# Routed expert block: gate and b2 operands padded with zeros to 128 rows, start products regrouped, a reciprocal cut in four

### What does this kernel compute?

```python
mod = (silu(c) @ wmod).reshape(4, 6, 1, -1)
sa, ca, ga, sb, cb, gb = (mod[:, i] for i in range(6))   # ga, gb kept away from zero: |.| >= 0.25
h = layernorm(x) * (1 + ca) + sa
x = x + ga * attention(h)            # in segments of 32 tokens, plus attention over segment heads
h = layernorm(x) * (1 + cb) + sb
gate = softmax(h @ gate_w + gate_b); top_g, top_i = top_k(gate, 2)
y = relu(einsum('bteh', h, w1) + b1) @ w2 + b2          # per expert
return x + gb * sum(top_g * y[top_i])
```

### What does the change do?

The b2 blocks and the transposed gates get 128 rows in place of 32, the added rows zero; a second memset clears the gates. All x2 products come first, then all b2 products, with the waits moved accordingly. The reciprocal of gb is made per batch, in the relu steps 16 to 19, where one instruction in step 16 made all of it.

```diff
@@ -106,7 +106,7 @@
         w1_sb, w2_sb = sb("w1_sb", [P, E, H]), sb("w2_sb", [P, E, HC, P])
         b1_rows = sb("b1_rows", [E * HC, P])
         b1_cols = sb("b1_cols", [P, E * HC])
-        b2_blocks = sb("b2_blocks", [TPB * E, TPB, P])
+        b2_blocks = sb("b2_blocks", [P, TPB, P])
 
         x_all = sb("x_all", [P, B, TPB, P])
         x2 = sb("x2", [P, B, TPB, P])
@@ -141,7 +141,7 @@
         slot = [sb(f"slot{b}", [P, TPB, TOP_K], U32) for b in range(B)]
         hotg = ring("hotg", 2, [P, TPB, TOP_K, E])
         dense = [sb(f"dense{b}", [P, TPB, E]) for b in range(B)]
-        denseT = sb("denseT", [TPB * E, B, P])
+        denseT = sb("denseT", [P, B, P])
         inv_gb = sb("inv_gb", [P, B, P])
 
         nt, cend, cst, rel, left, taken = (sb(n, [1, E]) for n in ("nt", "cend", "cst", "rel", "left", "taken"))
@@ -383,6 +383,7 @@
                     ).then_inc(rows_out[b][t // 2 if b in (1, 2) else 0], 16)
 
             nc.gpsimd.memset(b2_blocks[:], 0.0).then_inc(S["b2_zero"], 1)
+            nc.gpsimd.memset(denseT[:], 0.0).then_inc(S["b2_zero"], 1)
             pairs = [(t, k) for h in range(2) for k in range(TOP_K) for t in (2 * h, 2 * h + 1)]
             for i in range(1, B + 2):
 
@@ -747,23 +748,25 @@
                     mm = nc.tensor.transpose(BT[1][0:TPB * E, b * P:(b + 1) * P], dense[b][:].rearrange("p t e -> p (t e)"), ident[:])
                 mm.then_inc(S["gT_psum"], 1)
 
-            def start_sum(c):
+            def add_base(c):
+
+                b, half = parts[c]
+                pe.wait_ge(S["base_ok"], b + 1)
+                if c == 2:
+                    pe.wait_ge(S["gT_ok"], 1)
+                if c == 3:
+                    pe.wait_ge(S["xtT_ok"], TILES)
+                if c >= 6:
+                    pe.wait_ge(S["y_ok"], TILES - 1 + (c - 6))
+                product(SUM[c], ident[:], x2[:, b, half].rearrange("p t d -> p (t d)"), last=False)
+
+            def add_b2(c):
 
                 b, half = parts[c]
                 if c == 0:
                     pe.wait_ge(S["gT_ok"], 1)
                     pe.wait_ge(b2_in, 16 * TPB)
-                if c == 3:
-                    pe.wait_ge(S["xtT_ok"], TILES)
-                if c >= 6:
-                    pe.wait_ge(S["y_ok"], TILES - 1 + (c - 6))
-                product(SUM[c], denseT[:, b], b2_blocks[:, half].rearrange("g t d -> g (t d)"), last=False)
-
-            def add_base(c):
-
-                b, half = parts[c]
-                pe.wait_ge(S["base_ok"], b + 1)
-                product(SUM[c], ident[:], x2[:, b, half].rearrange("p t d -> p (t d)"), first=False, last=False)
+                product(SUM[c], denseT[:, b], b2_blocks[:, half].rearrange("g t d -> g (t d)"), first=False, last=False)
 
             def sum_picks(c):
 
@@ -878,8 +881,9 @@
                     gates_transposed()
             second(TILES - 1)
             for c in range(len(parts)):
-                start_sum(c)
                 add_base(c)
+            for c in range(len(parts)):
+                add_b2(c)
             for c in range(len(parts)):
                 sum_picks(c)
 
@@ -1218,13 +1222,14 @@
                 if j == 15:
 
                     dve.wait_ge(S["gT_psum"], 1)
-                    nc.vector.tensor_copy(denseT[:].rearrange("g b p -> g (b p)"), BT[1][0:TPB * E, :]).then_inc(S["gT_ok"], 1)
-                if j == 16:
-                    nc.vector.reciprocal(inv_gb[:], modB[:, :, GB]).then_inc(S["inv_ok"], 1)
+                    dve.wait_ge(S["b2_zero"], 2)
+                    nc.vector.tensor_copy(denseT[0:TPB * E].rearrange("g b p -> g (b p)"), BT[1][0:TPB * E, :]).then_inc(S["gT_ok"], 1)
+                if 16 <= j < 16 + B:
+                    b = j - 16
+                    nc.vector.reciprocal(inv_gb[:, b], modB[:, b, GB]).then_inc(S["inv_ok"], 1)
                 if 17 <= j < 17 + B:
                     b = j - 17
-                    if b == 0:
-                        dve.wait_ge(S["inv_ok"], 1)
+                    dve.wait_ge(S["inv_ok"], b + 1)
                     nc.vector.tensor_tensor(x2[:, b], x2[:, b], inv_gb[:, b:b + 1].broadcast_to([P, TPB, P]),
                                             ALU.mult).then_inc(S["base_ok"], 1)
```

### What does the profiler show before the change?

The page is one execution under the profiler, slowest core; times in us unless marked ns, Lnnn a source line. Parts: engine busy times, 40 slices in busy tenths (PEclk is TensorE's granted clock), DMA queues, the critical chain, the costliest instruction groups (busy, mean ns, idle before and its releaser), DMA issues.

```text
span 168.1 us, 4259 instructions
## 1 busy us (share of the span) xinstructions
PE 150.3 (89%) x1192; PEld 136.3 (81%) x1192; DVE 110.1 (66%) x522; ACT 86.3 (51%) x236; POOL 87.6 (52%) x119
## 2 busy tenths in 40 slices
PE   7499798899886956999999999699999999999993
PEld 2267687788775854999999999699999999978893
DVE  6478579687789889935646758997556655610172
ACT  1112672869775462697887555456556566310000
POOL 6212256410877878777777777535545554560000
PEclk9858999999999555599999999999999999999999
DMA  4910789700111115026442533311211000004944
GB/s 106 279 26 2 217 318 395 264 21 4 34 50 48 48 53 126 32 63 158 124 141 67 156 110 98 94 46 52 69 60 35 31 35 26 33 12 123 357 143 125
DMA packets 20271, 17.57 MB, mean 105 GB/s; under 512 B 3779, under 2 KB 16650, under 8 KB 20250
## 3 DMA queue, kind: packets, MB, share of 16 engines
q1 hardware_dynamic: 15786, 11.64, 23.5%
q0 software_dynamic: 2272, 4.24, 7.1%
q10 hardware_dynamic: 2192, 1.45, 2.7%
HBM read 11.42 MB, written 6.34 MB: 106 GB/s over the span
## 4 chain that ended last, share of the span: by engine, by line
PE 80%; DVE 7%; issue 4%; ACT 3%; DMA 3%; SPq 1%; DVEq 0%
PE BQ L723 21%; PE BV L738 11%; PE BM L738 10%; PE BQ L583 7%; PE BS L682 3%; PE BT L714 3%; DMA xc<-in_L_attn_Wo 3%; PE BS L810 3%; PE BV L583 2%; PE BT L702 2%; PE BT L583 2%; PE BS L583 2%; PE BV L648 1%; PE BT L594 1%; PE BT L695 1%
## 5 line engine op out<-in xcount | busy, mean ns | idle before, releaser
L1107 DVE TENSOR_SCALAR relu<-BQ,b_cols 128x128 f32<-128x128 f32 x132 | 37.1, 343 | 25.7 <-PE BQ L723 25.4
L403 POOL DMA_INDIRECT y_dram<-y,xt x39 | 38.4, 985 | 26.4 <-ACT y L483 15.7
L723 PE MATMUL BQ<-xtT,w_now 128*128 128x128 f32 x312 | 43.2, 283 | 0.2 <-issue 0.2
L381 POOL DMA_INDIRECT rows_dram<-rows,slot x32 | 31.7, 991 | 16.6 <-issue 7.9
L723 PEld LDWEIGHTS BQ<-xtT,w_now 128*128 128x128 f32 x312 | 39.7, 199 | 0.4 <-issue 0.4
L463 ACT ACTIVATE w_now<-w_sb 128x512 f32 x39 | 24.6, 631 | 7.3 <-issue 7.3
L738 PE MATMUL BV<-w_sb,relu 128*128 x160 | 21.7, 279 | 0.2
L738 PE MATMUL BM<-w_sb,relu 128*128 x152 | 20.2, 276 | 1.3 <-DVE relu L1107 1.3
L738 PEld LDWEIGHTS BV<-w_sb,relu 128*128 128x128 f32 x160 | 19.5, 192 | 1.1 <-issue 0.6
L467 ACT ACTIVATE xtT<-BT 128x128 f32<-128x128 f32 x39 | 11.1, 284 | 17.0 <-PE BT L714 17.0
L738 PEld LDWEIGHTS BM<-w_sb,relu 128*128 128x128 f32 x152 | 18.5, 192 | 1.5 <-issue 1.5
(11 more groups left out here) (227 smaller groups left out, 257.9 us busy)
## 6 DMA issues: line engine op xcount, KB each, us to landing
xt<-rows_dram SPq DMA_DIRECT2D x39, 65.0 KB, 1.9
w_sb<-in_L_ffn_w SPq DMA_DIRECT2D x1, 2048.0 KB, 10.1
x_all<-in_L_attn_x SPq DMA_DIRECT2D x4, 256.0 KB, 5.2
w_sb<-y_dram SPq DMA_DIRECT2D x4, 256.0 KB, 5.2
w_sb<-y_dram ACTq DMA_DIRECT2D x4, 256.0 KB, 5.5
out_x<-x_all SPq DMA_DIRECT2D x8, 128.0 KB, 1.8
modB<-mod_dram SPq DMA_DIRECT2D x3, 256.0 KB, 3.7
y_dram<-y,xt POOLq DMA_INDIRECT x39, 2.3
```

Source lines behind the costliest of these rows:

```text
L381: nc.gpsimd.indirect_dma_start(rows_dram, bass.IndirectOffsetOnAxis(slot[b][:, t, k:k + 1], 0), rows[b][:, k, t], None).then_inc(rows_out[ ...
L403: nc.gpsimd.indirect_dma_start(y_dram, bass.IndirectOffsetOnAxis(xt[i][:, DEST:DEST + 1].bitcast(U32), 0), y[i][:], None, bounds_check=N * ...
L723: mm = nc.tensor.matmul(FG[u][:, k * P:(k + 1) * P], w1_now[u][:, k * P:(k + 1) * P], xtT[u][:], start=True, stop=True)
L1107: ins = nc.vector.tensor_scalar(relu[u][:, k], FG[u][:, k * P:(k + 1) * P], b1_e[:, k:k + 1], 0.0, ALU.add, ALU.max)
```

### How fast was the old version?

| what | value |
|---|---|
| time, median of 3 (lowest, highest) | 169.75 us (168.44, 170.85) |
| the profiled execution: its time, its span | 169.9 us, 168.1 us |
| busy: TensorE, VectorE, ScalarE, GpSimd | 150.3, 110.1, 86.3, 87.6 us |
| chain that ended last | TensorE 80%, VectorE 7% |
| first VectorE add of two y rows starts (after 8.49 us idle, on the transfer) | 156.38 us |
| y transfers back from DRAM: issued; issue to landing, shortest, median, longest | 152.45 to 154.0 us; 3.3, 5.5, 7.1 us |
| GpSimd memset of the b2 blocks: start, length, idle behind it | 27.30 us, 0.53 us, 3.62 us |

### What was predicted before the run?

The prediction took the tail to be bound by TensorE, with all 16 start products on its chain of waits. It summed 169.75 - 2.9 (start products) - 1.2 (reciprocal) = 165.6 us, range 164.0 to 167.5.

### What happened to the run time?

Run time went down by 1.6%.

The changed kernel takes 167.28 us (median of 6, 166.63 to 167.69) against 169.76 us (168.44 to 170.85) for the kernel before. The ratio is 0.9844 with a 95% interval of 0.9805 to 0.9883: a gain of 2.5 us, between 2.0 and 3.3 us. The forecast was 165.6 us.

The account below looks back on a forecast made before the run.

Parts of the forecast that it names:

- this price: In the 16 start products on TensorE, each change between 32 and 128 rows costs about 0.19 us, 3.1 us in all.
- waits on the y transfers: Before the pick sums, transfers arrive about when needed; a few tenths may be lost, leaving 2.9 us of 3.1.
- the tail: From the last expert tile to the last pick sum, start products without row changes save 2.9 us after waits.
- The reciprocal: Between expert tiles, quarters of 0.84 us remove TensorE stalls of 1.31 and 0.20 us; about 0.5 returns; gain 1.2 us.
- the alternation of two accumulations: Start products: alternating accumulations, not row changes, cause 0.64 us each; part of no gain, 169.3 us; within 2%: 0.26.
- the transfers would end the tail: Tail: y transfers end it anyway, whatever the products take; part of no gain, 169.3 us; within 2%: 0.26.
- the split only spreads the stall: Expert tiles: the reciprocal in quarters only spreads its stall; part of no gain, 169.3 us; within 2%: 0.26.

### Why the direction was right and the size too large

**The main cause.** The gain comes from the changes between 32-row and 128-row products that are gone. Before the change the 16 start products, b2 with 32 rows and x2 with 128 in turn, took 0.64 us each, all on TensorE's path. With the padding alone, order untouched, each took 0.45 us, and the kernel took 167.9 us beside 170.2 (ratio 0.988, interval 0.981 to 0.996). With the order alone, b2 still at 32 rows, it took 167.2 us (ratio 0.988, interval 0.979 to 0.997); 32-row products in a block stepped at 0.45 us, and only the two changes at the edges of the block cost something: the pick sums, which add the y rows of each token, began 0.3 us later than with the padding. So either half of the change does the work of both. The forecast had this price right: 16 changes at 0.19 us are 3.1 us. The pick sums began 11.22 us after the last expert tile's second product before, and 8.13 us after.

The Trainium skill, page "TensorEngine Tiling (Array Packing)", Key Properties, says that changing the tiling mode drains TensorE. If 32-row and 128-row products are two such modes, that fits the 0.19 us per change in the traces; no run shows the drain itself.

Likewise the page "TensorE: Matmul & The Clock Gate" of the Trainium skill, LDWEIGHTS (loading the stationary operand), says that a 32-row load takes as long as a 128-row one. The traces nearly agree: a load took 181 to 188 ns with 32 rows and 191 to 193 ns with 128, and blocks of eight instructions step at 0.89 us with either.

**How much of it reaches the end.** The forecast took off 0.2 us for waits on the y transfers and counted 2.9 us. The trace of the changed kernel has 2.3 us: the tail from the last tile's second product to VectorE's last multiply went from 17.79 to 15.48 us. TensorE starts the pick sums 3.1 us earlier, but from their start to that last multiply it is 7.35 us instead of 6.57 (154.21 to 161.56 against 158.84 to 165.41), 0.8 us given back. Most of it is one wait on a transfer: the step into the fifth area's pick sum is 1.20 us instead of 0.52 (156.87 to 158.07), with 0.51 us of it idle. The rest lies mostly at the first two pick sums; the second needs an add on VectorE that could start only when its transfer had landed, at 154.68 us. The two steps there are 1.04 and 0.52 us instead of 0.89 and 0.45. In three other kernels (padding alone, order alone, and the changed kernel with one reciprocal) the products also ran at 0.45 us; there this phase took 6.8 to 7.1 us and the tail 15.2 us. So the products bring 2.3 to 2.6 us, and the loss between the 3.1 us and the end, counted as 0.2 us, was 0.5 to 0.8 us. The path also changed less than one trace suggests. In the profiled executions of the changed kernel and of the padding alone the chain runs through the last scatter to DRAM (2.12 us in the changed kernel) and a transfer back (6.19 us); with the order alone, and with one reciprocal and otherwise the same tail, it stays on TensorE. TensorE and the transfers now end nearly together. Leaving out all b2 products, 3.6 us of TensorE's work, made the kernel no faster (168.3 us); TensorE then stood 3.56 us for the first transfer, which released it 8.28 us after the last tile's second product, while the changed kernel begins its pick sums at 8.13 us.

**The reciprocal.** The forecast was 1.2 us; its own terms, waits of 1.31 and 0.20 us with about 0.5 us coming back, give 1.0 us, so 0.2 us of this term is a slip of the sum. In the traces the tiles from 16 to the last took 42.8 us with one reciprocal in four kernels and 41.96 and 41.72 us with four parts: 0.8 to 1.1 us. The mechanism held, and so did its limit: a quarter takes 0.94 us (0.84 had been estimated), and with the multiply and the relus VectorE needs 2.43 us for a tile that takes TensorE 1.9 us, so stalls of 0.1 to 0.4 us come back. The timed runs don't show this part: with one reciprocal put back the changed kernel took 167.4 us, ratio 0.985 with an interval of 0.979 to 0.991, beside 0.984 for the full change. That it is worth 0.8 us of the time is read from traces and not shown by times.

**The sum.** 2.3 and 0.8 us make 3.1 us where 4.1 were counted. Measured are 2.5 us, with an interval of 2.0 to 3.3 us. So the mechanism held and the size of two terms did not: the tail, 2.9 us counted and 2.3 found, because the waits on the y transfers were put too low; and the reciprocal, 1.2 us counted and 0.8 found. The measured time lies in the stated range, 0.2 us inside its slow end, but the likeliest outcome by the forecast, faster by over 2% at 0.72, did not come: the gain was 1.6%, inside the 2% to which 0.26 was given. The other 0.6 us between 3.1 and 2.5 us is not assigned. The first 104 us, which the change barely touches, varied by 2.3 us from one profile to another; that is enough to hide it.

**The rivals.** That the alternation of two accumulations was the cost fell with the padding alone, which alternates at 0.45 us. That the transfers would end the tail came true in part: waits on them took 0.5 to 0.8 us of 3.1, and they now stand in the way of more. That the split only spreads the stall was true of 0.4 to 0.7 us of 1.5.

### What carries over to other kernels?

Look in TensorE's timeline for products of different row counts in turn: if a group of four instructions steps slower than its neighbours of one kind, put like with like, or pad the smaller operand with zeros; doing both adds next to nothing. Before adding up a gain on one engine's path, find when the next input of that path arrives: 3.1 us of earlier readiness was worth 2.3 to 2.6 us, because transfers came due at the same moment. And where executions scatter by 1%, a part of a change worth half a per cent is read from stretches between fixed points of the program, over several traces, and not from the times.

### What was unexpected in the hardware?

In one trace TensorE's clock made the removal of work cost time. In the profiled execution of the kernel without b2 products the granted clock was 1.00, the level of 2.4 GHz, from 148.60 to 152.10 us. While TensorE stood idle for 3.56 us its mean was 0.92, so it fell before the idle time was over; from 155.87 to 161.12 us it was 0.50, the level of 1.2 GHz, and eight instructions took 1.84 us where they take 0.89. With TensorE busy again the mean was 0.74 from 161.12 to 162.90 us and 1.00 behind that. The tail was 1.8 us longer than with the products in. In the changed kernel the b2 products fill just this gap, and the granted clock stays at 1.00 in the tail. The times alone don't show the loss: the ratio to the kernel before is 0.989 (0.984 to 0.994) without the products and 0.984 (0.981 to 0.988) with them. By the Trainium skill, page "TensorE: Matmul & The Clock Gate", What's actually happening, the throttled state is the default and activity releases it; the clock of this trace, down behind an idle stretch and up again behind a busy one, agrees.

A change of row count has one price, paid in two parts. With the order alone changed, the first 32-row instruction comes 0.09 us late (151.22 to 151.76 is 0.54 us instead of 0.45), and the first eight take 1.00 us instead of 0.89, which is 0.11 us more. The sum is the 0.19 us of each change in alternation, but for rounding. Leaving the block costs 0.09 us ahead of the first pick sum (154.99 to 155.53); what follows it is mixed with waits on transfers. The loading of the stationary operand shows where the first part lies: elsewhere it starts 0.11 us ahead of its matmul (150.67 and 150.78), at the change both start at 151.76. Why a second part follows no run here shows.
